# Splitting a quantised tile into fp16 parts in rows and turning it by DMA transposes, in a gated cross-attention and FP8 feed-forward kernel

## What was changed

`dequantise` goes from ScalarE (eight instructions) to GpSimd (one). `high` and `low` are each one instruction over the whole row tile in SBUF, and write fp16 rows `hr` and `lr`; they lie in the space that two of the weight's row blocks had. SyncE's queue turns each by one DMA transpose (`turn_rows`, 256 KB each), once the layer of tile t-2 has read the buffer. `turn_tile` and its waits on the PSUM banks are gone. On VectorE, ScalarE, GpSimd and TensorE the order of the work in a slot changes too. In the diff below the declarations of the semaphores are left out.

```diff
         ht, lt = parts[:, 0], parts[:, 1]
+        rows = w_rows[:, 0:2, :].rearrange("p w d -> p (w d)").bitcast(F16).rearrange("p (a r d) -> p a r d", a=2, r=R2)
+        hr, lr = rows[:, 0], rows[:, 1]
         xt = sb("xt", [P, R2, KB, P], F32)
...
                 load_x(t.plus(R4))
+
+            def turn_rows(t):
+
+                r = t.place % R2
+                sp.wait_ge(hi_done, count(t))
+                wait_past(sp, ffn_ready, t.plus(-R2), NH)
+                sp.sem_inc(turn_allowed, 1)
+                sp.dma_start_transpose(ht[:, r], hr[:, r, :]).then_inc(h_turned[r], 16)
+                sp.wait_ge(lo_done, count(t))
+                sp.sem_inc(turn_allowed, 1)
+                sp.dma_start_transpose(lt[:, r], lr[:, r, :]).then_inc(l_turned[r], 16)
             def slot(k, live):
...
                                  x1[:, t.place, :]).then_inc(out_stored[t.place], 16)
+                if live(-1):
+                    turn_rows(k.plus(-1))
             reload(first(0))
+            turn_rows(first(0))
             reload(first(1))
...
                 r = t.place % R2
-                if t.static():
-                    may_gather(t)
+                may_gather(t)
+                pool.sem_inc(gather_allowed, 1)
                 for j in range(2):
...
                 pool.tensor_tensor(rstd2[:, r:r + 1], sumsq[:, r:r + 1], neg_half[:], ALU.pow).then_inc(rstd2_done, 1)
+
+            def dequantise(t):
+
+                r = t.place % R2
+                pool.wait_ge(q_done, count(t))
+                pool.tensor_tensor(blocks(xv[:, r, :]), blocks(qb[:, r, :]), wide(down[:, r, :]), ALU.mult).then_inc(xd_done, 1)
             pool.memset(ident[:], 0.0).then_inc(ident_cleared, 1)
...
             w_rounded(7)
+            dequantise(first(0))
             rstd_x(first(3))
             rstd_x1(first(1))
             gather(first(2))
             def slot(k, live):
                 if live(1):
-                    may_gather(k.plus(1))
+                    gather(k.plus(1))
+                if live(-1):
+                    dequantise(k.plus(-1))
+                if live(0):
+                    rstd_x1(k)
                 if live(2):
                     rstd_x(k.plus(2))
-                if live(1):
-                    gather(k.plus(1))
-                if live(0):
-                    rstd_x1(k)
             slots(pool, slot)
...
                 act.wait_ge(x1_done, count(t))
-                wait_past(act, ct_ready, t.plus(-R2), NH)
+                wait_past(act, lo_done, t.plus(-R2))
                 act.activation(xv[:, r, :], x1[:, t.place, :], ACT.Identity, scale=-float(D),
...
                 act.activation(up_abs[:, r, :], xv[:, r, :], ACT.Abs, scale=MAG_MUL).then_inc(a_done, 1)
-            def dequantise(t):
-
-                r = t.place % R2
-                act.wait_ge(q_done, count(t))
-                for f in range(KB):
-                    fs = slice(f * P, (f + 1) * P)
-                    ins = act.activation(xv[:, r, fs], qb[:, r, fs], ACT.Copy, scale=down[:, r, f:f + 1])
-                ins.then_inc(xd_done, 1)
-
             def high(t):
                 r = t.place % R2
-                wait_past(act, ffn_ready, t.plus(-R2), NH)
-                for h in range(NH):
-                    act.wait_ge(ct_ready, count(t, NH, h))
-                    act.activation(ht[:, r, h * KH:(h + 1) * KH, :], psX[h][:], ACT.Copy).then_inc(hi_done, 1)
+                if t.static() and t.number() == 0:
+                    act.wait_ge(w_ct_ready, R2 * NH)
+                act.wait_ge(xd_done, count(t))
+                wait_past(act, lo_done, t.plus(-R2))
+                if not t.static() or t.number() >= R2:
+                    act.wait_ge(h_turned[r], 16 * (picks(t) - 1))
+                act.activation(hr[:, r, :], xv[:, r, :], ACT.Copy).then_inc(hi_done, 1)
             def layer_half(t, h):
...
             def slot(k, live):
-                if live(2) and first_slot(k):
-                    x_cols(k.plus(2))
                 if live(1) and not first_slot(k):
                     exp_second(k.plus(1))
+                if live(2):
+                    x_cols(k.plus(2))
                 if live(0):
                     centre(k)
-                if live(2) and not first_slot(k):
-                    x_cols(k.plus(2))
                 if live(0):
                     squares(k)
                 if live(1) and first_slot(k):
                     exp_second(k.plus(1))
                 if live(-1):
-                    dequantise(k.plus(-1))
+                    high(k.plus(-1))
+                if live(2):
+                    scores_rows(k.plus(2))
                 if live(-2):
                     layer_half(k.plus(-2), 0)
-                if live(2):
-                    scores_rows(k.plus(2))
-                if live(-1) and first_slot(k):
-                    high(k.plus(-1))
                 if live(0):
                     scale_tile(k)
-                if live(-1) and not first_slot(k):
-                    high(k.plus(-1))
-                if live(-2) and first_slot(k):
-                    layer_half(k.plus(-2), 1)
                 if live(0):
                     magnitude(k)
-                if live(-2) and not first_slot(k):
+                if live(-2):
                     layer_half(k.plus(-2), 1)
...
                     pe.wait_ge(gates_done, 1)
-
-                wait_past(pe, hi_done, t.plus(-4), NH)
-                wait_past(pe, lo_done, t.plus(-4), NH)
                 wait_past(pe, xt_copied, t.plus(-1), NH)
...
                 pe.matmul(ps_sc, sct[:, t.place % R2, :], pair[:], start=True, stop=True).then_inc(sc_ready, 1)
-            def turn_tile(t):
-
-                pe.wait_ge(xd_done, count(t))
-                wait_past(pe, hi_done, t.plus(-1), NH)
-                wait_past(pe, lo_done, t.plus(-1), NH)
-                if not t.static() or t.number() + 3 < TILES:
-                    pe.wait_ge(xt_copied, count(t.plus(3), NH))
-                turn(xv[:, t.place % R2, :], psX, ct_ready)
-
             def layer(t, h, done, upto):
...
                     if h == 0:
-                        pe.wait_ge(hi_done, count(t, NH))
+                        pe.wait_ge(h_turned[r], 16 * picks(t))
                     wait_past(pe, ob_done, t.plus(-1), NH, h)
                 for i in range(done, upto):
                     if h == 0 and i == KB:
-                        pe.wait_ge(lo_done, count(t, NH))
+                        pe.wait_ge(l_turned[r], 16 * picks(t))
                     part, w, k = steps[i]
...
             w_turn(6)
-            turn_tile(first(0))
             scores(first(3))
             w_turn(7)
             def slot(k, live):
+                if live(2) and not first_slot(k):
+                    turn_x(k.plus(2))
                 if live(-2) and not first_slot(k):
                     layer(k.plus(-2), 0, 0, 8)
                 if live(2) and not first_slot(k):
-                    turn_x(k.plus(2))
+                    scores(k.plus(2))
                 if live(-2) and not first_slot(k):
...
                 if live(-2):
-                    layer(k.plus(-2), 1, 0, 12 if first_slot(k) else 4)
-                if live(2):
+                    layer(k.plus(-2), 1, 0, 12)
+                if live(2) and first_slot(k):
                     scores(k.plus(2))
-                if live(-2) and first_slot(k):
-                    layer(k.plus(-2), 1, 12, 20)
-                if live(-2) and not first_slot(k):
-                    layer(k.plus(-2), 1, 4, 8)
-                if live(-1):
-                    turn_tile(k.plus(-1))
-                if live(-2) and not first_slot(k):
-                    layer(k.plus(-2), 1, 8, 16)
-                if live(2):
+                if live(2) and not first_slot(k):
                     sum_scores(k.plus(2))
                 if live(-2):
-                    layer(k.plus(-2), 1, 20 if first_slot(k) else 16, STEPS)
+                    layer(k.plus(-2), 1, 12, STEPS)
+                if live(2) and first_slot(k):
+                    sum_scores(k.plus(2))
             slots(pe, slot)
...
                 r = t.place % R2
-                for h in range(NH):
-                    dve.wait_ge(hi_done, count(t, NH, h))
-                    ks = slice(h * KH, (h + 1) * KH)
-                    dve.tensor_tensor(lt[:, r, ks, :], psX[h][:], ht[:, r, ks, :], ALU.subtract).then_inc(lo_done, 1)
+                dve.wait_ge(hi_done, count(t))
+                if not t.static() or t.number() >= R2:
+                    dve.wait_ge(l_turned[r], 16 * (picks(t) - 1))
+                dve.tensor_tensor(lr[:, r, :], xv[:, r, :], hr[:, r, :], ALU.subtract).then_inc(lo_done, 1)
             def gated_sum(t):
...
             def slot(k, live):
-                if live(2):
-                    x_stats(k.plus(2))
-                if live(-1) and first_slot(k):
-                    add_magnitude(k.plus(-1))
                 if live(0):
```

(28 more changed lines are left out.)

## What the kernel has to compute

```python
# x: (4, 1024, 1024) f32, ctx: (4, 64, 1024) f32, itok: (1024, 4) indices of sets, weight: (1024, 1024)
def xattn(x, ctx, router, W_q, b_q, itok):        # on layernorm(x)
    scores = (x @ W_q.T + b_q) @ router.T / sqrt(1024)
    scores = where(set is among the token's four, scores, -inf)
    w, i = softmax(top_k(scores, 2))
    return w[0] * ctx[b, i[0]] + w[1] * ctx[b, i[1]]

def dequant(v, blocks):                            # x: blocks of 1x128, weight: blocks of 128x128
    amax = clip(max(abs(block)), 1e-4, None)
    q = (block * (448 / amax)).astype(float8_e4m3fn).astype(float32)
    return q * (amax / 448)

x = x + tanh(g_xattn) * xattn(layernorm(x), ...)
x = x + tanh(g_ffn) * bfloat16(dequant(layernorm(x)) @ dequant(weight).T)
```

## The kernel as it stood

| what | value |
|---|---|
| time, median of three runs | 527.98 us |
| the profiled execution's own time | 529.23 us |
| its span in the trace | 527.1 us |
| TensorE matmul busy | 468.1 us (89%) |
| VectorE busy | 442.9 us (84%) |
| ScalarE busy | 410.9 us (78%) |
| GpSimd busy | 157.9 us (30%) |
| DMA | 76.01 MB, 144 GB/s over the span |

### Profiler output for the unedited kernel

One profiled execution on the slowest core, in us unless ns is written; L12 is line 12 of the kernel. 1 busy time (PEld: TensorE's weight loads), 2 busy tenths in 40 slices (PEclk: granted clock), 3 DMA queues, 4 the chain that ended last, 5 costly groups with the idle time before them and its releaser, 6 DMA issues.

```text
span 527.1 us, 9083 instructions
## 1 busy us (share of the span) xinstructions
PE 468.1 (89%) x2772; PEld 266.0 (50%) x2772; DVE 442.9 (84%) x841; ACT 410.9 (78%) x1015; POOL 157.9 (30%) x167
## 2 busy tenths in 40 slices
PE   1955316987999999999999999999999999999996
PEld 1444215644555555555555555555555555554442
DVE  4699998778998989999988998899988998887641
ACT  1738578588888888888888888888888888888841
POOL 6677781033222222222222222222222222223000
PEclk9978566999999999999999999999999999999999
DMA  8922123134444444444444544454445444333012
GB/s 292 409 118 80 40 80 109 51 122 159 162 160 159 160 159 159 159 159 159 159 159 153 164 144 149 148 168 161 150 155 159 159 159 159 121 120 121 40 41 80
DMA packets 21974, 76.01 MB, mean 144 GB/s; under 512 B 3324, under 2 KB 3332, under 8 KB 21956
## 3 DMA queue, kind: packets, MB, share of 16 engines
q1 hardware_dynamic: 11600, 41.95, 21.7%
q0 software_dynamic: 9216, 33.56, 19.8%
q10 hardware_dynamic: 1140, 0.28, 0.3%
HBM read 59.00 MB, written 16.78 MB: 144 GB/s over the span
## 4 chain that ended last, share of the span: by engine, by line
PE 73%; DVE 10%; ACT 5%; issue 5%; DMA 2%; DVEq 2%; POOL 2%; SPq 0%; POOLq 0%
PE psF L885 54%; PE psX L749 10%; PE psS L851 5%; ACT xve L610 2%; DMA w_rows<-in_L_ffn_weight 1%; PE psF L808 1%; ACT xve L526 1%; DVE late L1093 1%; DMA picked<-in_ctx,idx 1%; POOL picked L453 1%; DVE qb L1137 1%; DVEq L1064 1%; DVE wt L1023 1%; PE psT L859 1%; DVE st L1049 1%
## 5 line engine op out<-in xcount | busy, mean ns | idle before, releaser
L885 PE MATMUL psF<-wt,late 128*128 128x512 f16 x1536 | 350.6, 379 | 0.0
L885 PEld LDWEIGHTS psF<-wt,late 128*128 128x128 f16 x1536 | 148.4, 99 | 159.6 <-issue 4.8
L440 POOL TENSOR_TENSOR rstd<-ve,neg_half 128x1 f32<-128x1 f32 x32 | 19.0, 594 | 234.7 <-DVE idx L1067 234.0
L610 ACT ACTIVATE xve<-qb,down 128x128 f32<-128x128 bf16 x256 | 78.3, 389 | 11.6 <-DVE qb L1137 10.4
L526 ACT ACTIVATE xve<-xve,up 128x128 f32<-128x128 f32 x256 | 78.0, 391 | 0.0
L453 POOL DMA_INDIRECT picked<-in_ctx,idx x64 | 69.4, 1085 | 27.0 <-issue 15.6
L627 ACT ACTIVATE ob<-psF,pow 128x512 bf16<-128x512 f32 x64 | 43.3, 676 | 36.1 <-PE psF L885 36.1
L1146 DVE TENSOR_TENSOR late<-psX,late 128x512 f16<-128x512 f32 x64 | 40.8, 677 | 8.3 <-ACT late L619 8.2
L1151 DVE SCALAR_TENSOR_TENSOR late<-ob,gates,late 128x1024 f32<-128x1024 bf16 x31 | 39.8, 1283 | 9.2 <-ACT ob L627 8.8
L1093 DVE SCALAR_TENSOR_TENSOR late<-picked,prob,xs 128x1024 f32<-128x1024 f32 x32 | 42.0, 1311 | 4.2 <-DMA out_x<-late 3.2
L556 ACT ACTIVATE xt<-psX 128x512 f32<-128x512 f32 x64 | 34.9, 595 | 12.4 <-PE psX L749 12.4
(11 more groups left out here) (94 smaller groups left out, 500.8 us busy)
## 6 DMA issues: line engine op xcount, KB each, us to landing
xs<-in_x SPq DMA_DIRECT2D x32, 512.0 KB, 3.3
out_x<-late SPq DMA_DIRECT2D x31, 512.0 KB, 5.7
w_rows<-in_L_ffn_weight SPq DMA_DIRECT2D x8, 512.0 KB, 11.9
late<-in_L_xattn_W_q SPq DMA_DIRECT2D x4, 1024.0 KB, 13.2
picked<-in_ctx,idx POOLq DMA_INDIRECT x64, 4.8
out_x<-late SPq DMA_DIRECT2D x2, 256.0 KB, 2.0
r_rows<-in_L_xattn_desc_router ACTq DMA_DIRECT2D x1, 256.0 KB, 7.2
tok_i<-in_itok_Sx ACTq DMA_DIRECT2D x1, 16.0 KB, 4.2
```

What stands on the lines that cost most here:

```text
L610: ins = act.activation(xv[:, r, fs], qb[:, r, fs], ACT.Copy, scale=down[:, r, f:f + 1])
L885: mm = pe.matmul(psF[h][:], part[:, r, k, :], wt[:, w, k, h * HALF:(h + 1) * HALF], start=(i == 0), stop=(i == STEPS - 1))
```

## Timing with the edit

Run time went down by 5.2%.

The changed kernel takes 500.85 us (median of four runs, 499.48 to 502.71) against 527.98 us before: a ratio of 0.948, 95% interval 0.946 to 0.950. It is faster by 27 us. The profiled execution took 500.84 us, with a span of 499.0 us.

What follows compares the result with a forecast made beforehand. VectorE and TensorE were to become nearly equal limits, with the store loop close by: 12.7 us a tile, 0.7 us less in some 28 slots, 20 us, less 2 us at the end, makes 510 us, between 498 and 545.

Steps and rivals of the forecast that it cites:

- The main cause: In the steady stretch TensorE sets the pace at about 13.4 us a tile; removing eight transposes takes off 1.04 us.
- 12.7 us a tile: Forecast steady tile after the change: 0.7 us less in some 28 slots, 20 us in all.
- TensorE's own limit: In the steady stretch, TensorE's time a tile without the eight transposes: about 12.35 us.
- VectorE's work: In the steady stretch, VectorE at 12.3 to 12.5 us a tile with its gaps, nearly equal to TensorE as limit.
- the loop from `add_set`: About 6.4 us through `gated_sum`, then a store landing in 5.7 us or more, close a loop of 12.3 to 13 us.
- GpSimd's multiply to hold VectorE up: Where both read two SBUF operands VectorE slows (an add of 1.28 us took 2.80); the new order should hide most.
- some 28 slots of 0.7 us: Steady slots, each 0.7 us shorter at 12.7 us a tile: a gain of 20 us.
- 2 us lost at the end: In the last tiles, DMA transposes take longer to land than 1.04 us, which gives 2 us back.
- The rival, the DMA: Transposes at a fifth of the rate add 8 us; engines need 14.3 us a tile, about 553 us; slower: chance 0.28.

## Looking back

### Why the prediction was right, and where its sum was off

**The main cause was as forecast: TensorE set the pace, and eight fp32 transposes a tile left it.** Before and after, TensorE is busy for 230.00 of 230 us in the steady stretch, and the tile fell from 13.41 to 12.53 us: 0.876 us in each of 25 tiles, 21.9 of the 28.1 us between the two spans. With eight idle transposes a tile added to the changed kernel, one set in each of TensorE's slots and read by nobody, the tile was 13.41 us again and the kernel took 526.2 us. With the multiply and the orders of VectorE and GpSimd changed but TensorE still turning the tile, it was 13.41 us too (523.3 us in all). The forecast took 1.04 us a tile off TensorE, the recorded duration of the eight (17.6 us of the 230). The next matmul's record begins before they end: from start to next start they take 0.87 us (312.50 to 313.37), and that is what came back.

**The step that failed: "12.7 us a tile".** The prediction put TensorE's own limit at 12.35 us a tile, and let two other limits give 0.35 us of the gain back: VectorE's work, and the loop from `add_set` through `gated_sum` and the store to the next use of the buffer. They gave nothing: the tile is TensorE's own 12.53 us. The 0.17 us between the two figures is 4 us over 25 tiles. The loop was built from 6.4 us of work, which was right (310.93 to 317.25 us in one pass of the changed kernel's trace), and from the median of 5.7 us to the landing of a store, which is 4.7 us in the changed kernel; VectorE waited for stores for 1.6 us in 230. Why stores land sooner was not tried. VectorE's busy time is 11.70 us a tile, from 12.10. That another limit lies near was right, however: with 44 matmuls in place of 48, 0.86 us less for TensorE, the tile fell by only 0.40 us, to 12.13, in the execution that was profiled, and by an estimated 0.7 us in the fastest one.

**GpSimd and the order.** The prediction expected GpSimd's multiply to hold VectorE up where both read two operands from SBUF, and the new order to hide it. In the changed kernel nothing is held up: the multiply takes 1.89 us beside the block maxima and the statistics, and neither is longer for it. The Trainium skill, "GPSIMD Engine Reference", section "Specifications", says that GpSimd shares its SBUF interfaces with VectorE and contends with instructions that have two SBUF inputs; the trace of the kernel before agrees, with an add of 1.28 us that took 2.80 beside a multiply while the weight was prepared. But in the steady slots the old order had no such cost to hide either: with the multiply alone moved to GpSimd it ran beside the maxima and an idle VectorE, and the adds still took 1.285 us. What the prediction did not see is the cost that the order does hide, a wait. The reciprocal root that VectorE's block scales need is made by GpSimd behind the multiply. With the statistics and the softmax moved away from between maxima and scales, and all else as changed, VectorE waited 1.5 us a tile for it (25.1 us in 17 slots) and the kernel took 533.0 us, 5 more than before the change. With the multiply alone moved to GpSimd in the kernel before, it took 545.0 us, and with VectorE's and GpSimd's new orders besides 523.3 us.

**Start and end.** The prediction counted some 28 slots of 0.7 us, nothing for the first ones, and 2 us lost at the end, where a transpose by DMA takes longer to land than TensorE's took. In the profiled executions the filled pipeline is reached 4.0 us earlier (127.04 against 131.00 us), and the end is 2.2 us shorter (58.7 against 60.9 us). At the end TensorE does wait for DMA transposes, but only three times and for 1.5 us in all (0.6 us before the last tile's layer), while four turns of 0.87 us or more are gone from it there. The last tile's high part, in the chain of work that ended last (start us, duration us):

```profile
480.04 1.06 ACT w_rows L639
481.20 3.20 DMA late<-w_rows
484.44 10.55 PE psF L884 x48
```

The early gain does not need the DMA transposes: with TensorE still turning the tile it was 6.8 us. Which of the moved instructions brings it was not tried, and its size is uncertain: with every DMA transpose from tile 2 on done twice, the same point lies at 124.49 us, 2.5 us earlier than in the changed kernel. Together: the slots gave 21.9 us in place of 20, the start 4.0 in place of nothing, and the end 2.2 in place of a loss of 2. That makes 28.1 us between the spans (27 by the medians) in place of the 18 forecast.

**The rival, the DMA.** The two transposes a tile were put at 1.6 us of the DMA engines at the rate of the plain transfers, and at 8 us in the rival. They take about 3.1 us a tile, twice the forecast's 1.6: the engines go from 6.3 to 9.4 us, within a tile of 12.53. With every transpose done twice the share was 0.95 and the kernel took 508.5 us, 7.7 more than with each done once. So the rival's limit exists, but it begins to cost somewhere between shares of 0.75 and 0.95, and even with twice the transposes ten of the 25 steady slots kept TensorE's pace.

### What to carry to other kernels

- Where one engine is busy for the whole of the steady stretch, a change is worth what it takes from that engine, measured from start to next start. Here the eight transposes took 0.87 us from start to next start and the tile fell by 0.88 us; 2.2 us a tile less on ScalarE alone brought nothing in those slots.
- Work moved to a less busy engine goes in front of what already waits there. Look for small results made behind it that the busy engines need (here a reciprocal root of 0.56 us behind a multiply of 1.89), and put independent work in the consumer's order to cover the wait: it was worth 32 us here (533.0 against 500.9), more than the change itself.
- A transpose by DMA in place of one by TensorE costs latency (3.0 us to landing), so it belongs where a whole slot lies between the writing and the use.

### What the runs showed of the hardware

- A DMA transpose of 128 x 1024 fp16 from SBUF to SBUF (256 KB) landed in 3.0 us, took 1.23 us of SyncE's queue to issue, and about 1,056 packets of 250 bytes. By the difference of the queue's shares it used about 1.6 us of all 16 engines: 161 GB/s, against 367 GB/s for the plain transfers of the same queue in the kernel before (41.95 MB in 0.217 of 527.1 us). The Trainium skill, "Advanced Engine Details and Errata", section "X-Bar Transpose (TRN2)", says that transpose DMAs are as fast as regular DMAs and gives 350 to 400 GB/s. The measured cost for each byte is 2.3 times that of plain transfers, and the measurement decides here.
- Beside them, with the DMA share at 0.75 in place of 0.47, the median store landed in 4.7 us against 5.7 before, a load of `x` in 3.4 against 3.3, and a gather in 5.2 against 4.8.
- GpSimd's issue of a gather, 1.08 us before, took 1.40 us on average in the changed kernel's steady slots, while TensorE had no free moment there.
